# Ternary weights of an MLP: quantised in steps inside the attention before it, turned tiles evicted by sets

## The edit

Quantising is taken apart into nine small steps on DVE, each ended by a semaphore, and a cast on ACT. They run inside the banded attention: set i belongs to pairs 9 + 3i to 11 + 3i, with a step behind the maxima of j = 2, 6 and 12 and the cast in j = 1 of the first of the three. The two additions that POOL did are steps of DVE now. The stage behind the attention keeps only the transposes: eight tiles of a set go into one PSUM bank, and one instruction evicts the set, DVE the even sets and ACT the odd ones.

```diff
@@ -331,6 +331,9 @@
 
     LATER_FROM = 2
     later_loads, later_landed = later if later else ((), None)
+
+    TERNARY_FROM = 9
+    TERNARY_AT = 2, 6, 12
 
     with ExitStack() as ctx:
         def sb(n, shape, dt=F32):
@@ -390,6 +393,10 @@
         def masked_by_product(h):
 
             return h % 2 == 1
+
+        def ternary_set(p):
+            i = (p - TERNARY_FROM) // 3
+            return i if ternary and 0 <= i < TERNARY_SETS else None
 
         def next_head(p, u, j):
             return (p, u, j) if j < NHS else (p + 1, 1 - u, j - NHS)
@@ -705,6 +712,8 @@
                         ahead = next_head(p + 1, 1 - u, j + LEAD)
                         if there(ahead[0]):
                             maxima(ahead[0], ahead[2])
+                        if j in TERNARY_AT and ternary_set(p) is not None:
+                            ternary.step(nc, v, ternary_set(p), 3 * ((p - TERNARY_FROM) % 3) + TERNARY_AT.index(j))
                         if j == 4 and not last:
                             values(p + 1, 1 - u)
                         if j == (5 if banded else 3) and there(p + 3):
@@ -814,6 +823,8 @@
                             exponentials(ahead[0], ahead[2])
                         if j == 0:
                             keep_maxima(p, u, 1)
+                        if j == 1 and ternary_set(p) is not None and (p - TERNARY_FROM) % 3 == 0:
+                            ternary.cast(nc, a, ternary_set(p))
                         if j == 8 and not last:
                             keep_maxima(p + 1, 1 - u, 0)
                         if there(p + 3):
@@ -1275,87 +1286,101 @@
     return nat, loads
 
 
-def ternary_weights(core, ctx, nat, landed):
+class Ternary:
+
+
+
+    STEPS = 9
+    FLOOR = 2.0 ** -27 * 1.3359375
+
+    def __init__(self, core, ctx, nat, landed):
+        self.core, self.nat, self.landed = core, nat, landed
+        sb = lambda n, shape, dt=F32: core.sb(f"tern_{n}", shape, dt, ctx=ctx)
+        self.quant = sb("quant", [P, TERNARY_SETS, WIDE], BF16)
+        self.half, self.a, self.b = (sb(n, [P, WIDE], BF16) for n in ("half", "a", "b"))
+        self.total, self.thr, self.nthr = (sb(n, [P, WIDE // GROUP]) for n in ("total", "thr", "nthr"))
+        self.scale = sb("scale", [P, WIDE // GROUP], BF16)
+        self.halved, self.made = core.sem("tern_halved"), core.sem("tern_made")
+
+    def cast(self, nc, act, i):
+        act.wait_ge(*self.landed)
+        wait(act, self.made, nth(i, self.STEPS, 0))
+        nc.scalar.activation(self.half[:], self.nat[:, i, :], ACT.Copy).then_inc(self.halved, 1)
+
+    def step(self, nc, v, i, k):
+        groups = lambda t: t.rearrange("p (g w) -> p g w", w=GROUP)
+        spread = lambda t: t.rearrange("p (g a) -> p g a", a=1).broadcast_to([P, WIDE // GROUP, GROUP])
+        half, a, b, total, scale, thr, nthr = (t[:] for t in (self.half, self.a, self.b, self.total, self.scale, self.thr, self.nthr))
+        if k == 0:
+            v.wait_ge(self.halved, i + 1)
+        wait(v, self.made, nth(i, self.STEPS, k))
+        if k == 0:
+            ins = nc.vector.tensor_reduce(total, groups(half), AX.X, ALU.add, apply_absolute_value=True)
+        elif k == 1:
+            ins = nc.vector.tensor_scalar(scale, total, 1.0 / GROUP, self.FLOOR, ALU.mult, ALU.max)
+        elif k == 2:
+            nc.vector.tensor_scalar(thr, scale, 257.0 / 512, None, ALU.mult)
+            ins = nc.vector.tensor_scalar(nthr, scale, -257.0 / 512, None, ALU.mult)
+        elif k == 3:
+            ins = nc.vector.tensor_tensor(groups(a), groups(half), spread(thr), ALU.is_gt)
+        elif k == 4:
+            ins = nc.vector.tensor_tensor(groups(b), groups(half), spread(nthr), ALU.is_lt)
+        elif k == 5:
+            ins = nc.vector.tensor_tensor(a, a, b, ALU.subtract)
+        elif k == 6:
+            ins = nc.vector.tensor_tensor(groups(b), groups(a), spread(scale), ALU.mult)
+        elif k == 7:
+            ins = nc.vector.tensor_tensor(a, b, half, ALU.subtract)
+        else:
+            ins = nc.vector.tensor_tensor(self.quant[:, i, :], half, a, ALU.add)
+        ins.then_inc(self.made, 1)
+
+
+def ternary_weights(core, ctx, quant):
 
 
     nc, ps = core.nc, core.ps
-    wide, sets = WIDE, TERNARY_SETS
     gu_rows = 2 * FF // P
+    gu_sets = TERNARY_SETS - NT
+    per = WIDE // P
     gu_t = core.sb("gate_up_t", [P, NT, 2 * FF], BF16, ctx=ctx)
     proj_t = core.sb("proj_t", [P, FF // P, D], ctx=ctx)
-    floor = 2.0 ** -27 * 1.3359375
     with ExitStack() as stage:
-        sb = lambda n, shape, dt=F32: core.sb(f"tern_{n}", shape, dt, ctx=stage)
-        half = sb("half", [P, sets, wide], BF16)
-        quant = sb("quant", [P, sets, wide], BF16)
-        total, thr, nthr = (sb(n, [P, wide // GROUP]) for n in ("total", "thr", "nthr"))
-        scale = sb("scale", [P, wide // GROUP], BF16)
-        up, dn, q = (sb(n, [P, wide], BF16) for n in ("up", "dn", "q"))
-        wh = [sb(f"wh{u}", [P, wide], BF16) for u in range(2)]
-        diff = sb("diff", [P, wide], BF16)
-        ident = sb("ident", [P, P], BF16)
-        halved, steps, added, turned, copied, id_made = (
-            core.sem(f"tern_{n}") for n in ("halved", "steps", "added", "turned", "copied", "ident"))
-
...
-        PER = 6
+        ident = core.sb("tern_ident", [P, P], BF16, ctx=stage)
+        turned, id_made = core.sem("tern_turned"), core.sem("tern_ident")
+
+        def evict(i):
+
+            tiles = ps[:, i, :].bitcast(BF16)
+            if i < gu_sets:
+                rows = WIDE // D
+                to = gu_t[:, :, i * rows * P:(i + 1) * rows * P].rearrange("p t (r n) -> p r t n", n=P)
+                return to, tiles.rearrange("p (r t n) -> p r t n", t=NT, n=P)
+            dt = i - gu_sets
+            return proj_t[:, :, dt * P:(dt + 1) * P], tiles.rearrange("p (f n) -> p f n", n=P)
+
         with nc.Block() as block:
             @block.vector
             def _(v):
                 nc.vector.tensor_copy(ident[:], core.ident).then_inc(id_made, 1)
-                for i in range(sets):
-                    done = lambda k: v.wait_ge(steps, nth(i, PER, k))
-                    v.wait_ge(halved, i + 1)
-                    nc.vector.tensor_reduce(total[:], groups(half[:, i, :]), AX.X, ALU.add, apply_absolute_value=True).then_inc(steps, 1)
-                    done(1)
-                    nc.vector.tensor_scalar(scale[:], total[:], 1.0 / GROUP, floor, ALU.mult, ALU.max).then_inc(steps, 1)
-                    done(2)
-
-                    nc.vector.tensor_scalar(thr[:], scale[:], 257.0 / 512, None, ALU.mult)
-                    nc.vector.tensor_scalar(nthr[:], scale[:], -257.0 / 512, None, ALU.mult).then_inc(steps, 1)
-                    done(3)
-                    nc.vector.tensor_tensor(groups(up[:]), groups(half[:, i, :]), spread(thr[:]), ALU.is_gt)
-                    nc.vector.tensor_tensor(groups(dn[:]), groups(half[:, i, :]), spread(nthr[:]), ALU.is_lt).then_inc(steps, 1)
-                    done(4)
-                    nc.vector.tensor_tensor(q[:], up[:], dn[:], ALU.subtract).then_inc(steps, 1)
-                    done(5)
-                    wait(v, added, 2 * (i - 1))
-                    nc.vector.tensor_tensor(groups(wh[i % 2][:]), groups(q[:]), spread(scale[:]), ALU.mult).then_inc(steps, 1)
-
-            @block.gpsimd
-            def _(g):
-                for i in range(sets):
-                    g.wait_ge(steps, nth(i, PER, PER))
-                    wait(g, added, 2 * i)
-                    nc.gpsimd.tensor_tensor(diff[:], wh[i % 2][:], half[:, i, :], ALU.subtract).then_inc(added, 1)
-                    g.wait_ge(added, 2 * i + 1)
-                    nc.gpsimd.tensor_tensor(quant[:, i, :], half[:, i, :], diff[:], ALU.add).then_inc(added, 1)
+                for i in range(0, TERNARY_SETS, 2):
+                    v.wait_ge(turned, i + 1)
+                    nc.vector.tensor_copy(*evict(i))
 
             @block.tensor
             def _(pe):
                 pe.wait_ge(id_made, 1)
-                for n, (_, i, at) in enumerate(tiles):
-                    pe.wait_ge(added, 2 * (i + 1))
-                    wait(pe, copied, n - 7)
-                    nc.tensor.transpose(ps[:, n % 8, 0:P // 2].bitcast(BF16), quant[:, i, at:at + P], ident[:]).then_inc(turned, 1)
+                for i in range(TERNARY_SETS):
+                    for k in range(per):
+                        mm = nc.tensor.transpose(ps[:, i, k * P // 2:(k + 1) * P // 2].bitcast(BF16), quant[:, i, k * P:(k + 1) * P], ident[:])
+                    mm.then_inc(turned, 1)
 
             @block.scalar
             def _(a):
-                a.wait_ge(*landed)
-                for i in range(sets):
-                    nc.scalar.activation(half[:, i, :], nat[:, i, :], ACT.Copy).then_inc(halved, 1)
-                for n, (out, _, _) in enumerate(tiles):
-                    a.wait_ge(turned, n + 1)
```

(12 more changed lines are left out.)

## The program it belongs to

```python
# stage 2, x: (8, 256 tokens, 64) after a layer norm; 8 heads of 8
scores = einsum('bhqd,bkhd->bhqk', q, k) / sqrt(d)
attn = softmax(where(abs(i - j) <= 64, scores, neg))
out = einsum('nit,io->not', relu(o @ w_out.T + b_out) * encodings, w_ct) + b_ct
# stage 3
def ternary_quant(w_fp32, g=64):
    w = w_fp32.astype(bfloat16)
    w_g = w.reshape(-1, g)
    scale = clip(mean(abs(w_g), axis=-1, keepdims=True), 1e-08, None)
    q = clip(round(w_g / scale), -1, 1)
    w_hat = (q * scale).reshape(w.shape)
    return w + stop_gradient(w_hat - w)
gate, up = split(x @ ternary_quant(w_gate_up).T, 2)     # w_gate_up: 2048 x 256
h = silu(gate) * up
out = rms_norm(h) @ ternary_quant(w_proj).T             # w_proj: 256 x 1024
```

## Baseline

| | |
|---|---|
| time, median of 3 (lowest to highest) | 2652.47 us (2649.92 to 2655.51) |
| the profiled execution: own time, span | 2666.59 us, 2664.7 us |
| whole span, busy: PE, DVE, ACT, POOL | 84%, 69%, 43%, 34% |
| banded attention, 700 to 800 us, busy: PE, DVE, ACT, POOL | 98.81, 76.80, 55.77, 24.83 us |
| weight stage, 1015 to 1076 us, busy: PE, DVE, ACT, POOL | 7.63, 50.84, 15.65, 25.47 us |
| granted TensorE clock in these two | 1.00, 0.50 |
| TensorE waiting for DVE's maxima, 500 to 900 us | 4.5 us in 21 waits |
| cast of one 128x1024 set on ACT | 1.04 us |

### Its profile

The page is one execution under the profiler, slowest core; times in us unless marked ns, Lnnn a source line. Parts: engine busy times, 40 slices in busy tenths (PEclk is TensorE's granted clock), DMA queues, the critical chain, the costliest instruction groups (busy, mean ns, idle before and its releaser), DMA issues. The chain is left out here.

```text
span 2664.7 us, 54852 instructions
## 1 busy us (share of the span) xinstructions
PE 2238.8 (84%) x19596; PEld 1625.4 (61%) x19596; DVE 1828.5 (69%) x4630; ACT 1153.3 (43%) x2616; POOL 898.1 (34%) x1507
## 2 busy tenths in 40 slices
PE   3777849999999992899988999599999997188695
PEld 3666626777777761899977777354555554155463
DVE  4999976777777768455555666678888886144255
ACT  1222215555555552222226666366666664032231
POOL 2555542222222213566650100233323330415322
PEclk8888869999999995899999999799999998599898
DMA  4000023443333320000000210235443340113434
GB/s 115 1 0 1 1 50 93 116 115 86 100 86 100 86 64 0 2 2 2 2 2 1 105 53 1 51 107 166 141 115 112 110 111 26 66 56 106 147 94 160
DMA packets 245916, 183.14 MB, mean 69 GB/s; under 512 B 28800, under 2 KB 237872, under 8 KB 244880
## 3 DMA queue, kind: packets, MB, share of 16 engines
q1 hardware_dynamic: 230640, 136.77, 19.1%
q0 software_dynamic: 10848, 38.67, 4.2%
q10 hardware_dynamic: 4160, 4.19, 0.5%
HBM read 94.47 MB, written 83.51 MB: 67 GB/s over the span
## 5 line engine op out<-in xcount | busy, mean ns | idle before, releaser
L773 ACT ACTIVATE xattn_pr<-ps 128x384 f32<-128x384 f32 (+1 forms) x1024 | 536.2, 541 | 380.7 <-PE ps L503 224.0
L644 DVE TENSOR_REDUCE xattn_mx<-ps 128x2 f32<-128x512 f32 (+1 forms) x768 | 465.7, 633 | 173.3 <-PE ps L488 90.8
L485 PE MATMUL ps<-xattn_kp,xattn_qp 96*128 96x192 bf16 (+1 forms) x2048 | 395.5, 265 | 47.9 <-DMA xattn_kp<-xattn_rows 27.0
L500 PE MATMUL ps<-xattn_qp,xattn_kp 128*128 128x192 bf16 (+1 forms) x2048 | 409.7, 262 | 11.8 <-ACT xattn_pr L773 7.1
L518 PE MATMUL ps<-xattn_pr,xattn_vs 128*32 128x256 f32 (+1 forms) x4096 | 306.7, 371 | 0.5 <-ACT xattn_o L778 0.3
L500 PEld LDWEIGHTS ps<-xattn_qp,xattn_kp 128*128 128x128 bf16 x2048 | 179.3, 97 | 156.4 <-ACT xattn_pr L773 79.8
L485 PEld LDWEIGHTS ps<-xattn_kp,xattn_qp 96*128 96x128 bf16 x2048 | 191.7, 99 | 91.0 <-issue 29.8
L503 PE MATMUL ps<-xattn_band,xattn_ident 128*128 128x192 bf16 x1024 | 210.4, 246 | 0.0
L1013 PE MATMUL ps<-ffn_parts,gate_up_t 128*128 128x128 bf16 x3072 | 194.2, 220 | 2.1 <-DVE ffn_parts L1131 2.1
L1013 PEld LDWEIGHTS ps<-ffn_parts,gate_up_t 128*128 128x128 bf16 x3072 | 184.1, 99 | 16.4 <-DVE ffn_parts L1131 2.5
L848 POOL TENSOR_TENSOR xattn_rest<-xattn_qk,xattn_parts 128x512 f32<-128x512 f32 x64 | 74.0, 1156 | 351.8 <-ACT xattn_parts L796 351.8
(11 more groups left out here) (313 smaller groups left out, 4644.2 us busy)
## 6 DMA issues: line engine op xcount, KB each, us to landing
xattn_rows<-xattn_parts SPq DMA_DIRECT2D x128, 192.0 KB, 2.1
xattn_qp<-xattn_rows SPq DMA_DIRECT2D x256, 96.0 KB, 2.8
xattn_kp<-xattn_rows SPq DMA_DIRECT2D x256, 96.0 KB, 3.1
xattn_rows<-xattn_parts SPq DMA_DIRECT2D x128, 128.0 KB, 2.1
moe_rows_in<-region_zero POOLq DMA_DIRECT2D x6, 1677.0 KB, 8.0
moe_xb<-moe_rows_in SPq DMA_DIRECT2D x78, 129.0 KB
xattn_rows<-xattn_parts SPq DMA_DIRECT2D x128, 64.0 KB, 1.8
moe_row<-moe_rows_out SPq DMA_DIRECT2D x16, 512.0 KB, 8.5
```

Source lines behind the costliest of these rows:

```text
L485: mm = nc.tensor.matmul(out, qp[u][s][0:R_MAX, h, mt * P:(mt + 1) * P], kp[u][s][0:R_MAX, h, lo:lo + width], start=True, stop=not by_product)
L500: mm = nc.tensor.matmul(out, kp[u][s][:, h, nt * P:(nt + 1) * P], qp[u][s][:, h, lo:lo + width], start=True, stop=not banded)
L644: ins = nc.vector.tensor_reduce(mx[s][:, h * NT:(h + 1) * NT], of, AX.X, ALU.max)
L773: nc.scalar.activation(out, src, ACT.Exp, scale=HD ** -0.5).then_inc(exped, 1)
```

## Expected

The prediction took the banded attention to be bound by TensorE, busy 98.8 us of 100, with DVE busy 77. It summed 2652.5 - 49 (weight stage) + 11 (stalls) = 2614 us, range 2603 to 2630.

## Measured

The edit saved 1.6% of the run time.

The changed kernel takes 2609.31 us (median; 2606.14 to 2611.76) against 2652.32 us: a ratio of 0.9836, 95% interval 0.9819 to 0.9854: 43 us or 1.6% less, clear of the noise.

What follows compares the result with a forecast made beforehand.

Steps and rivals of the forecast that it cites:

- The stage removed: Weight stage before the first MLP, run alone: 57.5 us falls to about 8.4 us, removing 49 us.
- a chain in which sets are handed from engine to engine: Old weight stage: six sets handed from DVE to POOL to TensorE, which is nearly idle, in 57.5 us.
- The steps added: Banded attention, bound by TensorE: some 7 us of DVE work per set, 43 us for six, costing 11 us.
- the terms it named: TensorE stalls per step: about 0.7 or 0.2 us behind j = 6, about 0.4 behind j = 12.
- A 1.22 us step behind j = 6: Attention, after the maxima of head 10: exceeds 0.64 us of slack and stalls TensorE by about 0.7 us.
- the slack that the forecast had read there: Behind j = 6: 0.64 us from head 10's maxima at 717.35 to TensorE wanting its bank for head 12 at 717.99.
- A 0.69 us step there: Attention, behind j = 6: with what follows, it stalls TensorE by 0.2 us.
- Steps of 1.2 us behind j = 2: Attention, behind j = 2: DVE has room there; no stall was counted.
- the cast on ACT: Attention: the cast fits ACT's idle time; no cost was counted.
- The step that failed: Behind j = 12: TensorE already waits for DVE once a pair, so a 0.69 us step costs about 0.4.
- The way to the other side: Attention: DVE steps meet POOL's passes, 54 stalls of about a microsecond give back 54 us; 2657 us; slower 0.02.
- What was read as a warning: One small threshold operation took 1.77 us on average where its like took 0.17, cited for DVE steps meeting POOL's passes.

## Review

### Why the prediction was right

The prediction was 2614 us, 2603 to 2630; it is 2609.3. The main cause of the 43 us is that the quantising, done before by DVE while TensorE idled, now runs inside a stage that TensorE bounds and in which DVE has time to spare. With the new steps put back behind the attention, and everything else kept, the kernel took 2646.55 us: 37 of the 43 us are the place. The remaining 6 us or so (6.6 us by the ratio of 0.9975 to the kernel before in the same runs) are what the new form is worth where the old one stood.

*The stage removed: forecast 57.5 to 8.4 us, 49 saved.* Right; it is 6.64 us, and from the attention's last statistics to the MLP's first normalisation 50.8 us are saved. The forecast took 6.9 us for 48 transposes by a burst of eight; back to back they took 5.30, and DVE evicts a bf16 set in 0.69 us. Eviction by sets is little of it: with tiles evicted singly the stage took 8.9 us and the kernel 2607.1, not to be told from 2609.3. The forecast saw in the old stage a chain in which sets are handed from engine to engine. The rows show that DVE set its pace: from the second set on, one set's reduction started 8.82 us behind the one before, and DVE worked through without a pause, in part held up by POOL (below). POOL and TensorE followed.

*The steps added: forecast 11 us of stall from 43 us of DVE work.* The mechanism was right, one term too large. The attention from its first pair's statistics to its last grew by 6.05 us. The forecast gave each set 1.8 us of stall (the terms it named make 1.7); it was 0.89, from three pairs of 19.70, 19.17 and 19.02 us instead of 19.00 each, or 5.3 us over six sets. A 1.22 us step behind j = 6 was put at 0.7 us: that pair went from 19.00 to 19.70 us, and with the step moved to j = 5 to 19.08, so the place j = 6 cost 0.62. That is the step less the slack that the forecast had read there, 1.22 - 0.64 = 0.58. A 0.69 us step there was put at 0.2 and cost 0.09 (19.17 to 19.08). Steps of 1.2 us behind j = 2 and the cast on ACT were put at nothing, and the pair that holds the cast and such a step took 19.02 us. The step that failed is j = 12: a 0.69 us step was to cost 0.4 us, since TensorE waits for DVE there in every pair; with the middle step moved to j = 5, the two pairs of a set that have such a step took 19.08 us, so it cost at most 0.1. TensorE's wait is for the maxima of j = 15, behind the new x and its statistics; between the step and these DVE still had slack. Timeline of DVE around that place, before:

```profile
704.66 0.54 DVE L644 TENSOR_REDUCE xattn_mx<-ps 128x2 f32<-128x384 f32 x1
...
705.37 0.36 DVE L639 CUSTOM_DVE_ANT_0 xattn_masked<-ps,xattn_band 128x192 bf16<-128x192 f32 x1
...
706.20 0.56 DVE L644 TENSOR_REDUCE xattn_mx<-ps 128x2 f32<-128x384 f32 x1 [0.18 <-PE ps L488]
```

and after:

```profile
668.79 0.55 DVE L651 TENSOR_REDUCE xattn_mx<-ps 128x2 f32<-128x384 f32 x1
669.25 0.67 DVE L1329 TENSOR_TENSOR tern_a<-tern_a,tern_b 128x1024 bf16<-128x1024 bf16 x1
669.86 0.34 DVE L646 CUSTOM_DVE_ANT_0 xattn_masked<-ps,xattn_band 128x192 bf16<-128x192 f32 x1
...
670.42 0.55 DVE L651 TENSOR_REDUCE xattn_mx<-ps 128x2 f32<-128x384 f32 x1
```

From one reduction to the next it was 1.54 us and is 1.63: the step added 0.09. Before, the masked maxima, which wait for the reduction to be done, began 0.71 us after it had started; the step, which need not wait for it, began after 0.46. So the step used 0.25 us of that hand-over, and behind it 0.27 us, the idle 0.18 among them. The slack here was the distance of starts minus what back-to-back issue needs, more than the idle time of the list.

*The way to the other side: every step meeting POOL's passes and stalling TensorE by a microsecond.* TensorE was not stalled so, but for most steps the meeting was not put to the test. In the attention of the changed kernel no reduction, compare or product of 1.2 us runs beside a POOL pass at all. The forecast had not looked where POOL's passes lie, so that much of it came out right by luck. The twelve plain passes behind j = 12 do meet one, for 0.54 us each, and there POOL gave way: its pass took 1.55 us beside them and 1.16 everywhere else, while the DVE pass kept its 0.67. Before, and beside such a step after:

```profile
705.27 1.16 POOL L850 TENSOR_TENSOR xattn_parts<-xattn_rest,xattn_parts 128x512 bf16<-128x512 f32 x1 [0.81 <-DVE xattn_mx L644]
669.39 1.55 POOL L861 TENSOR_TENSOR xattn_parts<-xattn_rest,xattn_parts 128x512 bf16<-128x512 f32 x1 [0.81 <-DVE xattn_mx L651]
```

What was read as a warning, a 16-wide operation of 1.77 us, belongs to the old stage, where in five of its six runs it took 2.09 us and ended with a POOL pass:

```profile
1022.20 1.21 DVE L1318 TENSOR_REDUCE tern_total<-tern_half 128x16 f32<-128x1024 bf16 x1
...
1024.56 2.13 POOL L1341 TENSOR_TENSOR tern_quant<-tern_half,tern_diff 128x1024 bf16<-128x1024 bf16 x1
1024.63 2.09 DVE L1324 TENSOR_SCALAR tern_nthr<-tern_scale 128x16 f32<-128x16 bf16 x1
...
1031.02 1.21 DVE L1318 TENSOR_REDUCE tern_total<-tern_half 128x16 f32<-128x1024 bf16 x1
```

With no POOL in that stage the same operation took 0.17 us. The Trainium skill (SBUF — State Buffer, Terms) says that DVE and GpSimd share a port pair, held for a full instruction, and that the loser blocks; these rows agree, 2.09 us beside a POOL pass of 2.13. Taking POOL out is thus the smaller part of the gain: with its two passes moved to DVE, sets in the stage follow one another at 7.77 us instead of 8.82.

What stays open: of the 6.05 us, 0.34 us fall on one pair, which is longer in every kernel with steps in the attention, and 0.45 us on the last interval of the drain, which lies between 8.3 and 9.3 us in the six profiles and differs by 0.5 us between the two kernels without steps in the attention. The 1.3 us at the attention's start come ahead of any step, and that stretch lies between 71.3 and 73.0 us in the six profiles. No experiment separates these.

### What to carry to other kernels

A stage paced by one engine can be won back for the most part if it is cut into steps and put into an earlier stage that another engine bounds: here the same steps took 50 us in a stage of their own, and moved they left one of 7 us and lengthened the attention by 6. The cost was decided by where the steps stand in the program order of their engine: 44 us of DVE work lengthened the attention by 1, 6 or 19 us at three sets of places. Look for the place at which the engine waits for its producer, put the step just ahead of that wait, and judge by the distance of equal marks, since the waits and the busy share of TensorE showed none of the loss or only a part of it.

### What the runs showed of the hardware

DVE evicted eight bf16 tiles (128x1024) from one PSUM bank in 0.69 us where the output is bf16 and in 1.23 us where it is f32; ACT took 1.02 us for either. A compare on DVE against a value spread over groups of 64 took 1.22 us, a plain pass over two bf16 tiles of the same size 0.67 to 0.69. A 16-wide DVE operation beside a POOL pass took 2.09 us instead of 0.17, and a POOL pass beside a plain DVE pass took 1.55 us instead of 1.16.
